# Eight-core attention block: tile 1's query and key stack made by TensorE, and a new table of stage positions

### Which function is being tuned?

```python
h = layernorm(x) * (1 + ca) + sa                  # ca, sa, ga, ... = silu(c) @ wmod
q, k, v = silu(short_conv(h @ W.T, w)) for q, k, v; beta = sigmoid(h @ Wb.T)
delta = delta_rule(q, k, v, beta)                 # chunks of 32: u_i = u - w S; o = q S + attn u_i; S += k^T u_i
paths = (fir3(v), fir63(v), delta, v)
p = softmax(gelu([h, stats(paths)] @ W1 + b1) @ W2 ...)   # then a floor, renormalised
x = x + ga * (rmsnorm(sum(p_i * path_i)) @ Wo)
h = layernorm(x) * (1 + cb) + sb
for e in range(4):                                # tile e of 128 positions
    xn = layernorm(h[e])[:, :128 >> e]
    q[e], k[e], v[e] = xn @ w[:, :128 >> e].T + b
o = softmax(q k^T / sqrt(128)) v                  # 8 heads of 16, all 512 keys
x = x + gb * (o @ Wo, cut by tile, + h)
```

### Which lines change?

Tile 1 joins tiles 2 and 3: its stack is made by TensorE too, in banks 7, 1 and 6, and only tile 0's goes through DRAM. The stack's products, one stage until now, become three stages (low keys, queries, high keys) with positions of their own, and so do the copies out of them. c is put as a column ahead of x, so that one transfer loads c and the first half of x, and the transfer of c alone is gone. The table of positions and the filler matmuls of each step are replaced by others, and seven semaphores of GpSimd's fills become one counter. The picking matrices for queries, sized by the first tile in TURNED, grow from two heads to four.

```diff
-    long_stats=(-4, -4, -4, -4),
-    delta_path=(0, 0, 0, 1),
+    long_stats=(-1, -5, -6, -6),
+    delta_path=(0, 0, -1, -1),
     delta_stats=(1, 1, 0, 2),
-    hidden=(2, 2, 1, 1),
-    gelu=(0, 4, 3, 5),
-    logits=(3, 3, 3, 9),
-    gate_logits=(3, 4, 4, 7),
-    gate_shift=(3, 5, 4, 7),
-    gate_exp=(3, 5, 6, 9),
-    gate_shares=(5, 6, 5, 9),
+    hidden=(2, 2, 1, 4),
+    gelu=(1, 5, 3, 5),
+    logits=(3, 3, 3, 5),
+    gate_logits=(4, 4, 3, 6),
+    gate_shift=(5, 5, 4, 7),
+    gate_exp=(3, 7, 6, 9),
+    gate_shares=(6, 6, 5, 9),
     mix_terms=(7, 7, 6, 10),
-    square_mixed=(4, 8, 10, 11),
-    mix_squares=(8, 8, 9, 11),
-    mixed_rms=(5, 10, 12, 12),
-    mix_norm=(9, 9, 10, 12),
+    square_mixed=(5, 8, 12, 11),
+    mix_squares=(8, 8, 8, 11),
+    mixed_rms=(9, 9, 12, 15),
+    mix_norm=(9, 9, 10, 11),
     project_out=(10, 10, 12, 12),
-    residual=(11, 10, 14, 13),
-    second_norm=(11, 11, 14, 14),
-    second_rstd=(12, 13, 13, 17),
-    second_norm_end=(13, 12, 15, 15),
+    residual=(10, 10, 13, 13),
+    second_norm=(11, 10, 13, 14),
+    second_rstd=(13, 11, 14, 16),
+    second_norm_end=(13, 12, 14, 15),
     third_stats=(13, 12, 16, 15),
-    third_rstd=(15, 16, 18, 17),
-    third_norm=(14, 13, 17, 15),
-    turn=(15, 15, 17, 16),
-    scale_normed=(15, 17, 18, 18),
-    project=(16, 15, 19, 19),
-    project_v=(21, 16, 21, 23),
-    split0=(17, 18, 19, 21),
-    take_v=(24, 25, 25, 23),
-    rest1=(17, 17, 19, 22),
-    split1=(24, 20, 24, 21),
-    rest2=(22, 19, 21, 23),
-    split2=(38, 4, 39, 19),
-    stack=(27, 3, 28, 34),
-    take_stack=(52, 44, 26, 44),
-    stack_early=(31, 3, 22, 36),
-    take_stack_early=(37, 40, 25, 21))
+    third_rstd=(15, 14, 17, 19),
+    third_norm=(14, 13, 17, 16),
+    turn=(15, 14, 17, 17),
+    scale_normed=(15, 16, 18, 22),
+    project=(16, 15, 18, 18),
+    project_v=(18, 19, 21, 21),
+    split0=(16, 18, 22, 29),
+    take_v=(21, 24, 24, 31),
+    rest1=(16, 17, 19, 20),
+    split1=(19, 20, 23, 30),
+    rest2=(20, 20, 21, 21),
+    stack_low=(None, 20, 22, 22),
+    stack_q=(None, 20, 23, 27),
+    stack_high=(None, 22, 22, 40),
+    take_q=(None, 21, 24, 24),
+    take_low=(None, 24, 30, 41),
+    take_high=(None, 24, 27, 60))
 
 SCORES_LAG = {1: 27, 2: 27}
 
-TURNED = (2, 3)
-
-HIGH_BY_ACT = (3,)
+TURNED = (1, 2, 3)
...
-HIGH_BY_ACT = (3,)
+HIGH_BY_ACT = (1, 3)
...
-KEPT = {0: (5, 4, 0), 1: (2, 0, 1), 2: (3, 4, 3), 3: (0, 1, 0), 4: (0, 1, 1), 5: (0, 0, 2), 6: (0, 2, 0), 7: (0, 5, 0),
-        8: (0, 2, 4), 10: (2, 0, 5), 11: (0, 2, 5), 12: (2, 4, 0), 13: (1, 0, 0), 14: (5, 2, 4), 15: (4, 1, 0), 16: (6, 1, 0),
-        18: (3, 0, 0), 21: (1, 0, 0), 24: (1, 1, 1), 25: (0, 0, 3), 26: (0, 1, 3), 28: (1, 0, 0)}
+KEPT = {0: (5, 0, 0), 1: (2, 0, 1), 2: (1, 5, 2), 3: (2, 2, 0), 4: (0, 1, 2), 6: (0, 1, 1), 7: (1, 3, 3), 8: (0, 1, 6), 9: (3, 0, 0),
+        10: (1, 0, 2), 11: (0, 11, 1), 12: (0, 2, 0), 13: (1, 2, 0), 14: (4, 4, 3), 15: (1, 0, 4), 16: (0, 4, 0), 17: (0, 2, 1),
+        18: (2, 0, 2), 19: (0, 2, 5), 20: (0, 0, 1), 21: (2, 3, 5), 23: (5, 0, 3), 24: (4, 0, 2), 25: (1, 1, 0), 26: (0, 1, 0)}
+FILLED = {name: n + 1 for n, name in enumerate(("onesb", "constants", "v", "mean_sq", "st", "vaug", "mm"))}
...
-        x, xh, x1, xn = sb("x", T), sb("xh", T), sb("x1", T), sb("xn", T)
+        c_and_x = sb("c_and_x", 1 + T)
+        c_vector, x = c_and_x[:, 0:1], c_and_x[:, 1:]
+        xh, x1, xn = sb("xh", T), sb("x1", T), sb("xn", T)
-        c_vector = sb("c_vector", 1)
...
-        low_bank, high_bank, q_bank = ([bank[b][0:ROWS].rearrange("p (h n) -> p h n", n=P) for b in (2, 0, 3)])
+        stack_bank = lambda t, part: bank[((7, 1, 6) if t == 1 else (2, 0, 3))[part]][0:ROWS].rearrange("p (h n) -> p h n", n=P)
+        low_bank, high_bank, q_bank = (partial(stack_bank, part=part) for part in range(3))
...
-                sp.dma_start(tiles(x)[:, 0:2, :], a["x"][:, 0:2, :]).then_inc(s("x_low_loaded"), 16)
+                sp.dma_start(c_and_x[:, 0:1 + HT], a["c_and_x"][:, 0:1 + HT]).then_inc(s("x_low_loaded"), 16)
...
+                        if 2 * step + (slot > 0) >= 4 * TC + LAGS["stack_high"][1]:
+                            pe.wait_ge(s("high_stacked"), 1)
...
-                def stack(t):
-                    n = TURNED.index(t)
-                    if n == 0:
+                def turn_stack(t, z, to, hs, turned):
+                    for h in hs:
+                        for r in range(3):
+                            m = pe.matmul(to[:, h % LOWER], pick(z, r, h), parts5[:, t, r, z], start=r == 0, stop=r == 2)
+                    m.then_inc(s(turned), 1)
+
+                def stack_low(t):
+                    if t == 1:
                         pe.wait_ge(s("picks_loaded"), 16 * 2)
+                        pe.wait_ge(s("u_ready"), NC)
+                    elif t == 2:
                         pe.wait_ge(s("gelu_ready"), 2 * NT)
+                    else:
+                        pe.wait_ge(s("low_stacked"), t - 1)
+                    pe.wait_ge(s("split2"), t + 1)
+                    turn_stack(t, 1, low_bank(t), range(LOWER), "low_turned")
+
+                def stack_q(t):
+                    if t == 1:
+                        pe.wait_ge(s("delta_ready"), NT - 1)
+                    if t == 3:
+                        pe.wait_ge(s("q_stacked"), t - 1)
+                    turn_stack(t, 0, q_bank(t), range(queries(t)), "q_turned")
+
+                def stack_high(t):
+                    if t == 1:
+                        pe.wait_ge(s("delta_ready"), NT)
+                    elif t == 2:
                         pe.wait_ge(s("logits_taken"), NT)
                     else:
-                        pe.wait_ge(s("low_stacked"), n)
-                        pe.wait_ge(s("high_stacked"), n)
-                        pe.wait_ge(s("q_stacked"), n)
-                    pe.wait_ge(s("split2"), t + 1)
-                    for z, to, hs, turned in ((1, low_bank, range(LOWER), "low_turned"), (0, q_bank, range(queries(t)), "q_turned"),
-                                              (1, high_bank, range(LOWER, FH), "high_turned")):
-                        for h in hs:
-                            for r in range(3):
-                                m = pe.matmul(to[:, h % LOWER], pick(z, r, h), parts5[:, t, r, z], start=r == 0, stop=r == 2)
-                        m.then_inc(s(turned), 1)
+                        pe.wait_ge(s("high_stacked"), t - 1)
+                    turn_stack(t, 1, high_bank(t), range(LOWER, FH), "high_turned")
...
-                    elif i == 0:
+                    if i == 0:
                         for z in range(2):
                             pe.wait_ge(s(f"stacked{z}"), 16 * TURNED[0])
...
-                act.dma_start(tiles(x)[:, 2:4, :], a["x"][:, 2:4, :]).then_inc(s("x_high_loaded"), 16)
-                act.dma_start(c_vector[:], a["c"]).then_inc(s("c_loaded"), 16)
+                act.dma_start(c_and_x[:, 1 + HT:], a["c_and_x"][:, 1 + HT:]).then_inc(s("x_high_loaded"), 16)
                 ln_exp_table(act)
-                act.wait_ge(s("c_loaded"), 16)
-                act.activation(silu[:, 1:2], c_vector[:], ACT.Exp, scale=-1.0).then_inc(s("c_exp"), 1)
-                act.wait_ge(s("constants_filled"), 1)
+                act.wait_ge(s("x_low_loaded"), 16)
+                act.activation(silu[:, 1:2], c_vector, ACT.Exp, scale=-1.0).then_inc(s("c_exp"), 1)
+                act.wait_ge(s("filled"), FILLED["constants"])
...
-                def take_stack(t):
+                def take_low(t):
                     act.wait_ge(s("low_turned"), TURNED.index(t) + 1)
-                    act.activation(kst[0:ROWS, 0:LOWER, P * t:P * t + P], low_bank, ACT.Copy).then_inc(s("low_stacked"), 1)
+                    act.activation(kst[0:ROWS, 0:LOWER, P * t:P * t + P], low_bank(t), ACT.Copy).then_inc(s("low_stacked"), 1)
+
+                def take_high(t):
                     if t in HIGH_BY_ACT:
                         act.wait_ge(s("high_turned"), TURNED.index(t) + 1)
-                        act.activation(kst[0:ROWS, LOWER:, P * t:P * t + P], high_bank, ACT.Copy).then_inc(s("high_stacked"), 1)
+                        act.activation(kst[0:ROWS, LOWER:, P * t:P * t + P], high_bank(t), ACT.Copy).then_inc(s("high_stacked"), 1)
...
-                def take_stack(t):
+                def take_q(t):
                     dve.wait_ge(s("q_turned"), TURNED.index(t) + 1)
-                    dve.tensor_copy(qst[0:ROWS, 0:queries(t), P * t:P * t + P], q_bank[:, 0:queries(t)]).then_inc(s("q_stacked"), 1)
+                    dve.tensor_copy(qst[0:ROWS, 0:queries(t), P * t:P * t + P], q_bank(t)[:, 0:queries(t)]).then_inc(s("q_stacked"), 1)
+
+                def take_high(t):
                     if t not in HIGH_BY_ACT:
                         dve.wait_ge(s("high_turned"), TURNED.index(t) + 1)
-                        dve.tensor_copy(kst[0:ROWS, LOWER:, P * t:P * t + P], high_bank).then_inc(s("high_stacked"), 1)
```

(52 more changed lines are left out.)

### Where does the old version spend its time?

The page is one execution under the profiler, slowest core; times in us unless marked ns, Lnnn a source line. Parts: engine busy times, 40 slices in busy tenths (PEclk is TensorE's granted clock), DMA queues, the critical chain, the costliest instruction groups (busy, mean ns, idle before and its releaser), DMA issues.

```text
span 123.1 us, 4280 instructions; the slowest of 8 cores (119.6 to 123.1 us)
## 1 busy us (share of the span) xinstructions
PE 103.6 (84%) x1786; PEld 62.6 (51%) x1786; DVE 89.3 (73%) x346; ACT 58.8 (48%) x139; POOL 20.0 (16%) x38
## 2 busy tenths in 40 slices
PE   6987788999999999868879997805399896999992
PEld 2454427454544556546436653603287584526771
DVE  0468899999995675786998789787295989531931
ACT  4173417196411327718635944964114142489840
POOL 8013830000346930000000000000008300000000
PEclk9999999999999999999999999996556999599997
DMA  3899999810003000000000103471300000000011
GB/s 99 198 156 245 235 219 376 294 47 5 5 5 85 5 5 5 3 5 0 8 0 11 37 0 79 93 157 33 78 5 0 0 0 5 0 0 0 5 43 43
DMA packets 8450, 7.98 MB, mean 65 GB/s; under 512 B 6432, under 2 KB 7536, under 8 KB 8176
## 3 DMA queue, kind: packets, MB, share of 16 engines
q1 hardware_dynamic: 8144, 7.58, 24.4%
q10 hardware_dynamic: 288, 0.13, 0.5%
HBM read 6.67 MB, written 1.05 MB: 63 GB/s over the span
## 4 chain that ended last, share of the span: by engine, by line
DVE 41%; PE 35%; DMA 10%; issue 4%; ACT 4%; SPq 3%; ACTq 0%; DVEq 0%
PE psum L499 5%; DMA qk_slots<-parts 4%; PE psum L751 4%; PE psum L828 4%; DMA c_vector<-in_c 4%; DVE mx_tile L1432 3%; PE psum L775 3%; PE psum L859 2%; DMA early<-qk_slots 2%; DVE kF L1202 2%; PE psum L852 2%; SPq L460 2%; DVE early L1240 2%; PE psum L475 2%; SPq L463 1%
## 5 line engine op out<-in xcount | busy, mean ns | idle before, releaser
L499 PE MATMUL psum<-onesb 128*128 128x384 bf16 x99 | 21.8, 328 | 0.1
L1432 DVE TENSOR_REDUCE mx_tile<-psum 128x2 f32<-128x512 f32 (+4 forms) x16 | 9.9, 650 | 3.5 <-PE psum L775 3.4
L499 PEld LDWEIGHTS psum<-onesb 128*128 128x128 bf16 x99 | 8.1, 98 | 4.1 <-DVE paths L1310 0.3
L775 PE MATMUL psum<-early 96*128 96x128 bf16 (+3 forms) x41 | 6.4, 275 | 3.9 <-DMA early<-qk_slots 3.0
L1090 ACT ACTIVATE shared<-psum 128x512 f32<-128x512 f32 (+1 forms) x16 | 8.2, 570 | 2.2 <-PE psum L828 2.1
L1160 POOL TENSOR_TENSOR base<-h,fourth 128x512 f32<-128x512 f32 x1 | 1.3, 1266 | 48.3 <-DVE h L1399 48.3
L370 ACT ACT_TABLE_LOAD x6 | 7.7, 1283 | 1.7 <-PEq L1634 1.6
L480 PE MATMUL psum<-onesb 128*128 128x384 bf16 x25 | 7.0, 440 | 1.2 <-POOL onesb L1106 1.2
L980 ACT ACTIVATE WU<-psum 128x128 f32<-128x128 f32 x8 | 2.2, 278 | 11.0 <-PE psum L635 11.0
L520 PE MATMUL psum<-hT,early 128*128 128x512 f32 (+3 forms) x16 | 7.3, 598 | 0.0
L775 PEld LDWEIGHTS psum<-early 96*128 96x128 bf16 x41 | 3.2, 107 | 6.2 <-issue 3.2
(11 more groups left out here) (268 smaller groups left out, 255.6 us busy)
## 6 DMA issues: line engine op xcount, KB each, us to landing
shared<-in_toep SPq DMA_DIRECT2D x1, 1536.0 KB, 16.3
fourth<-in_fourth SPq DMA_DIRECT2D x1, 1098.0 KB, 20.1
third<-in_third SPq DMA_DIRECT2D x1, 838.0 KB, 17.7
picks<-in_picks SPq DMA_DIRECT2D x1, 576.0 KB, 17.3
early<-qk_slots SPq DMA_DIRECT2D x3, 192.0 KB, 2.9
early<-in_taps SPq DMA_DIRECT2D x2, 256.0 KB, 8.4
qk_slots<-parts SPq DMA_DIRECT2D x4, 96.0 KB, 2.4
first<-in_first SPq DMA_DIRECT2D x1, 258.0 KB, 3.2
```

Of the source, the lines that this page charges most:

```text
L499: pe.matmul(bank[to][:, P:], onesb[:, 0:P], onesb[:], start=False, stop=True, skip_group_check=True)
L775: ins = pe.matmul(bank[MAX_BANKS[i]][:, keys * m:keys * m + keys], qst[0:ROWS, h, P * tq:P * tq + P], kst[0:ROWS, h, first_key:first_key + ...
L1432: dve.tensor_reduce(mx3[:, t - 1, ns[0]:ns[-1] + 1], bank[MAX_BANKS[i]][:, 0:keys * len(ns)].rearrange("p (m k) -> p m k", k=keys), AX, AL ...
```

### How long did it take before?

| what | before |
|---|---|
| median of 3 runs (lowest to highest) | 124.63 us (124.41 to 125.74) |
| the profiled execution, its own time | 124.94 us |
| span of its slowest core (all cores) | 123.1 us (119.6 to 123.1) |
| TensorE matmul busy | 103.6 us (84%) |
| VectorE busy | 89.3 us (73%) |
| ScalarE busy | 58.8 us (48%) |
| GpSimd busy | 20.0 us (16%) |
| chain that ended last: VectorE, TensorE, DMA | 41%, 35%, 10% |
| in it: store of the stacks to DRAM, their reload, load of c | 4.3%, 2.4%, 3.7% |
| granted TensorE clock, 76.0 to 88.3 us and 88.3 to 104.0 us | 0.83, 0.80 |

### What did the forecast say?

It took the chain up to the scan, then tile 3's path to the end as the bound, with VectorE's maxima bounding the stretch once the wait goes: 124.6 - 1.1 - 1.9 - 1.0 + 0.5 = 121.1 us, range 119.2 to 122.9 us.

### Faster or slower?

New time over old: 0.957, so faster.

The changed kernel takes 119.6 us (median of 6 runs, 119.09 to 120.33), the kernel before 125.17 us on the same chip. The ratio is 0.957, with a 95% interval from 0.951 to 0.964, so 5.4 us are gained, where 3.5 us were forecast. In some executions of most kernels one die (cores 0 to 3 or 4 to 7) lies over 1% behind the other at a lower clock; ratios and intervals leave these out, and of the kernel with tile 1's stack through DRAM (first experiment) only one execution of six, 122.21 us, remains. The profiled execution took 119.09 us and its slowest core's span is 116.1 us; before it was 123.1 us. It is the shortest of the six (the slowest core's span is 116.1 to 118.0 us, median 117.3).

A forecast was written before the change was run, and what follows sets the result against it.

The forecast's parts named there:

- The load of c: At the start, c in x's first transfer lets the logarithm follow the variances: 1.1 us off the chain up to the scan.
- The scan, taken as even: In the scan, each step still waits for the same short products and additions despite the new table: no change.
- counter-case: In the scan, 16 reordered steps lose 0.25 us each as VectorE's stages delay the subtraction: 4 us back, 125.1 us.
- The wait for tile 1's stack: After the scan, tile 3's output projection no longer stands behind scores awaiting tile 1's stack from DRAM: 1.9 us off.
- The clock: After the scan, without the DMA wait TensorE's clock stays up: about 1.0 of 1.5 us seen, VectorE's maxima then bounding.
- The loss of 0.5 us at the logits: After the scan, tile 1's copies out of PSUM and tile 3's logits behind tile 1's first products cost 0.5 us together.

The follow-up runs named there:

- first experiment: The changed kernel with tile 1's stack sent through DRAM again, table, three stages and c beside x staying new: 122.27 us, median of 6 runs.

### Why was the prediction right in direction and short in size?

The main cause of the 5.4 us is the new table of positions with its fillers, and not the route of tile 1's stack. With the stack on TensorE and the old table the kernel took 125.1 us, a ratio of 0.999 (0.994 to 1.004) to the kernel before; with the new table and the stack still through DRAM it took 122.3 us beside 125.65 us, so 3.4 us by the medians. The route adds the other 2 us (without an interval), and only under the new table. Both kernels had the new load of c, which was never tried alone; it is an estimated 0.7 us of either. Within the table, putting back only the old positions and fillers of the scan costs 1.6 us (ratio 0.970, where the full change has 0.957), and the rest lies after the scan.

The forecast was 121.1 us with a range from 119.2 to 122.9 us, and 119.6 us was measured. That it lies within the range is in part luck: one term was too large and credited to the wrong part of the change, and it stood against a gain in the scan that the sum did not have.

- **The load of c, 1.1 us forecast.** c was to come with x, so that the logarithm of the variances no longer waits for it. Right mechanism, mis-sized term. The logarithm follows the variances now, but it begins only 0.54 us earlier on the core that was read, since x itself landed 0.53 us later there. Before, c came late by an amount that differed from core to core: the logarithm began 1.5 to 2.7 us after x had landed, and in the changed kernel 1.4 us after it on every core. The last product on VectorE ahead of the scan began at 37.4 us in the median core before and at 37.1 us after; over the four profiled kernels with the old load and the seven with the new one these medians average 37.6 and 36.9 us, so the term is an estimated 0.7 us.
- **The scan, taken as even.** This step failed. From the first to the last subtraction the scan went from 32.57 to 31.09 us in the trace, 1.5 us, and the kernel with the scan's old positions and fillers put back was 1.6 us slower. The forecast took each step of the scan to wait for the same short products and additions, but other stages of VectorE and TensorE stand in order between them. The forecast's own counter-case, that the reordered steps would lose 0.25 us each, named the same lever with the wrong sign.
- **The wait for tile 1's stack, 1.9 us forecast.** The wait of tile 3's output projection did go (1.92 us to 0.15 us), and the DMA wait of 2.96 us with it. The term was too large, and its attribution to TensorE's products failed. Under the old table the products took the DMA wait away and gained nothing: they stood ahead of tile 3's logits, and VectorE waited 2.03 us ahead of the copy. The wait came from the order in the DMA queue: tile 0's late parts held up tile 1's stores. Moving tile 0's split alone, two numbers of the old table, took the wait away and gained 1.2 us (ratio 0.991, 0.986 to 0.995). With the projection put ahead of the scores, which removes its wait and not the DMA's, the kernel gained 0.6 us (0.995, 0.990 to 1.000).
- **The clock, 1.0 us forecast.** The clock does stay up: tile 2's 30 products take 2.0 us where they took 3.40, and the granted clock from the projection to the maxima is 1.00 and was 0.80. But it was not the DMA wait that had cost it, as the forecast had it. Before, TensorE was granted 1.00 up to 84.14 us and 0.51 from there to the first scores at 88.26 us: the clock fell behind 3.45 us in which TensorE waited for VectorE's normed rows of tile 2, and was down when the DMA wait began. The two kernels of the old table in which the DMA wait was gone (by the products, or by tile 0's earlier split) show the same: 3.4 to 3.5 us of idle time ahead of tile 2's transpose, and mean clocks of 0.93 to 0.97 on every core. In the changed kernel products and fillers fill that idle time, of which 0.9 us at a stretch is left; with 22 in place of 46 fillers after the scan it was 2.3 us, and the clock fell on every core. In the spans the fall's price is larger than forecast, about 2 us: with the DRAM route and the new table, one execution had cores with and without it, and the same instructions took 2.3 us longer on a core with it. In the time it is not shown: the kernel with fewer fillers took 120.1 us, the same ratio of 0.957. The Trainium skill, "TensorE: Matmul & The Clock Gate", section "HAM oscillation — how this bites in real kernels", describes a wait for a DMA between short groups of matmuls that drops TensorE to half its clock. In this trace the clock also drops to half (0.51), but behind a wait for VectorE.
- **The loss of 0.5 us at the logits.** The mechanism was right and the size somewhat low: tile 3's logits begin 4.6 us after its last scan result is taken, and began 3.8 us after it before, so 0.8 us. The size hangs on the table: with all 36 products ahead of them under the old table they begin 5.5 us after it, 1.7 us later than before.

What the sum lacked is the scan, 1.5 us, and in the profile the last stretch behind the maxima, which no term named: 19.1 us before at a granted clock of 0.88, 18.1 us after at 1.00. Other kernels of this study that had 1.00 there took 18.0 to 18.1 us for it too. This fall is apart from the earlier one: with the scan's old positions the clock was 1.00 up to the maxima and 0.88 behind them, and the stretch took 19.2 us. How much of the measured time it is stays open, since five of the six executions of the changed kernel had a slowest core with a mean clock of 0.980 to 0.986.

The Trainium skill, "PSUM — Partial Sum Buffer", section "Engine vs sequencer instructions", calls the queues of ScalarE and VectorE strictly first in, first out, and has matmuls start in program order. The runs agree: moving one copy on VectorE, which waited 3.58 us at the head of its queue, behind other work took 1.6 us off by the ratios to the kernel before (1.010 to 0.997).

### What carries over to other kernels?

A wait for a DMA should first be followed back through its queue: an earlier transfer with a late operand holds up every later one, and an earlier start of that operand can take the wait away without another route (here 1.2 us for two numbers of the table). A fall of the clock should be dated before it is put down to a wait: here it came ahead of the wait that looked like its cause (0.51 from 84.14 us, the DMA wait up to 88.26 us). A stage added to in-order engines costs what stands behind it, on the engine that produces and on the one that copies out, so a route and its positions have to be judged together. And after such a change each part should be tried alone: here the stack on TensorE, which the change is named for, gained nothing under the old table and about 2 us under the new one.

### What was not expected of the hardware?

In one execution of one program TensorE's clock fell on some cores and not on others. With the DRAM route and the new table, after 2.05 us of idle time ahead of tile 2's transpose on both, core 2 kept 1.00, while core 5 was granted 0.67 from 81.0 to 84.2 us and 0.86 for the 16.7 us behind; their spans were 115.8 and 119.0 us. Gaps of 3.4 to 3.5 us at this place, as in the kernel before, and of 2.3 us in the changed kernel with fewer fillers were followed by the fall on every core (0.93 to 0.97 over the span).

A transfer of 0.5 KB took 4.5 us to land where transfers of 128 KB issued beside it took 2.6 and 2.8 us; as a column of the larger one it landed with it, and those took 3.2 and 3.4 us in the changed kernel's profile, 2.7 and 2.9 us in that of the kernel with tile 1's stack through DRAM again.
